# A DMA queue in the order of events, later inversions, and a lead of 14 units for the score maxima

**Profiler page.** The page is one execution under the profiler, slowest core; times in us unless marked ns, Lnnn a source line. Parts: engine busy times, 40 slices in busy tenths (PEclk is TensorE's granted clock), DMA queues, the critical chain, the costliest instruction groups (busy, mean ns, idle before and its releaser), DMA issues. The chain is left out here.

```text
span 1503.0 us, 24542 instructions
## 1 busy us (share of the span) xinstructions
PE 1389.0 (92%) x8330; PEld 1127.9 (75%) x8330; DVE 879.6 (59%) x1696; ACT 681.5 (45%) x1106; POOL 361.8 (24%) x354
## 2 busy tenths in 40 slices
PE   6899999699999999999999899999978988997894
PEld 4555444588888888888888777888867876787783
DVE  6689786755555555555555744444446647655555
ACT  4267566243444344434443355555543344454431
POOL 0101222311122112211221312333340035633100
PEclk9789787889999999999999999999999969999996
DMA  8712320112111111111110013555523133433000
GB/s 284 206 30 40 79 41 16 61 53 63 42 42 42 63 42 42 42 63 42 42 43 27 15 35 78 142 136 142 146 77 120 57 114 102 132 104 99 24 1 28
DMA packets 60805, 111.11 MB, mean 74 GB/s; under 512 B 11959, under 2 KB 31865, under 8 KB 59849
## 3 DMA queue, kind: packets, MB, share of 16 engines
q1 hardware_dynamic: 58873, 105.20, 24.4%
q0 software_dynamic: 1872, 5.13, 1.0%
HBM read 91.04 MB, written 19.10 MB: 73 GB/s over the span
## 5 line engine op out<-in xcount | busy, mean ns | idle before, releaser
L1273 DVE TENSOR_TENSOR hidden_l<-silu_l,up_l 128x512 f32<-128x512 f32 x128 | 88.0, 688 | 220.5 <-ACT silu_l L1211 220.5
L1211 ACT ACTIVATE silu_l<-gate_l 128x512 f32<-128x512 f32 x128 | 76.6, 599 | 309.3 <-PE up_l L77 309.3
L838 DVE TENSOR_REDUCE maxima<-a_scores 128x1 f32<-128x512 f32 x256 | 160.9, 680 | 38.4 <-PE a_scores L788 38.1
L813 ACT ACTIVATE probs<-b_scores 128x1024 f32<-128x1024 f32 x128 | 131.0, 1025 | 71.9 <-PE b_scores L748 71.9
L1244 POOL TENSOR_TENSOR gu_lo_l<-gu_raw_l,gu_hi_l 128x1024 fp32r<-128x1024 f32 x31 | 74.4, 2399 | 298.3 <-ACT gu_hi_l L1203 298.3
L77 PE MATMUL out_l<-dn_hi_l,h_lo_l 128*128 128x256 f32 x512 | 144.9, 283 | 0.0
L76 PE MATMUL out_l<-dn_lo_l,h_hi_l 128*128 128x256 f32 x512 | 144.9, 283 | 0.0
L75 PE MATMUL out_l<-dn_hi_l,h_hi_l 128*128 128x256 f32 x512 | 144.7, 283 | 0.0
L1297 DVE SCALAR_TENSOR_TENSOR x_sb<-out_l,cw,x_sb 128x256 f32<-128x256 f32 x256 | 109.0, 478 | 22.4 <-PE out_l L77 18.1
L1279 DVE TENSOR_TENSOR h_lo_l<-hidden_l,h_hi_l 128x512 fp32r<-128x512 f32 x128 | 102.1, 797 | 3.2
L75 PE MATMUL gate_l<-xnT_hi_n,gu_hi_l 128*128 128x512 f32 x256 | 101.1, 395 | 2.3 <-DVE xnT_lo_n L192 2.3
(11 more groups left out here) (527 smaller groups left out, 3539.9 us busy)
## 6 DMA issues: line engine op xcount, KB each, us to landing
gu_raw_l<-w_units SPq DMA_DIRECT2D x32, 512.0 KB, 3.9
spread_l<-cw_rows SPq DMA_DIRECT2D x64, 256.0 KB, 3.8
dn_raw_l<-w_units SPq DMA_DIRECT2D x32, 256.0 KB, 2.6
k_stack<-k_stacks SPq DMA_DIRECT2D x16, 384.0 KB, 6.2
staged_l<-w_experts SPq DMA_DIRECT2D x24, 256.0 KB, 2.7
up_raw_l<-w SPq DMA_DIRECT2D x40, 128.5 KB, 3.3
dn_raw_l<-w SPq DMA_DIRECT2D x40, 128.0 KB, 2.0
k_stacks<-kq_parts SPq DMA_DIRECT2D x8, 512.0 KB, 4.1
```

Of the source, the lines that this page charges most:

```text
L813: act.activation(probs[u % 4][:, :, :], b_scores[:, u % 2, :, :], ACT.Exp, scale=SCALE).then_inc(exp_done, 1)
L838: dve.tensor_reduce(maxima[k // 16][:, row, kh:kh + 1], a_scores[:, (AU * r + k) % A_BANKS, :], X, ALU.max).then_inc(a_read, 1)
L1211: act.activation(silu[:, q % 2, :], gate[:, q % 2, :], ACT.Silu).then_inc(silu_done, 1)
L1273: dve.tensor_tensor(hidden[:, q % 2, :], silu[:, q % 2, :], up[:, q % 2, :], ALU.mult).then_inc(hidden_done, 1)
```

**Old kernel.**

| | before |
|---|---|
| median of 3 runs | 1516.91 us (1505.22 to 1525.0) |
| profiled execution, own time | 1504.83 us |
| profiled execution, span | 1503.0 us |
| mean granted TensorE clock | 0.935 of full speed |
| TensorE (PE) busy | 1389.0 us, 92% |
| VectorE (DVE) busy | 879.6 us, 59% |
| ScalarE (ACT) busy | 681.5 us, 45% |
| GpSimd (POOL) busy | 361.8 us, 24% |

**Task.**

```python
EMB, HEADS = (256, 16)
HEAD_DIM = EMB // HEADS
q = _linear(x, Wq, bq).reshape(B, S, HEADS, HEAD_DIM).transpose(0, 2, 1, 3)
k = _linear(y, Wk, bk).reshape(B, -1, HEADS, HEAD_DIM).transpose(0, 2, 1, 3)
v = _linear(y, Wv, bv).reshape(B, -1, HEADS, HEAD_DIM).transpose(0, 2, 1, 3)
score = jnp.einsum('bhqd,bhkd->bhqk', q, k) / jnp.sqrt(jnp.float32(HEAD_DIM))
weights = jax.nn.softmax(score, axis=-1)
attn = jnp.einsum('bhqk,bhkd->bhqd', weights, v)
attn = attn.transpose(0, 2, 1, 3).reshape(B, S, EMB)
return _linear(attn, Wo, bo)
```

**Change tried.** Three things. The tiles for the maxima run LEAD = 14 units ahead and not 16: 28 tiles stand before the first unit and not 32, and the last four tiles of a round are issued in the first two units of that same round. The queue issues its transfers in another order; the stacks and the gathering of the sums now stand between the store and the load of the maxima of half 1, and the trip of the inverses stands around the store of the next half 0. The inversion of the sums of round r - 2 stands after tile 12 of round r on VectorE, where that of r - 3 stood before tile 0; normalising and the splitting of the output weights on GpSimd come two rounds earlier.

```diff
--- before.py
+++ after.py
@@ -583,7 +583,8 @@
     SCALE = float(HD) ** -0.5
     A_BANKS, BLOCK = 3, 32
     ROWS_OF = HALVES * HG
-    CONSTANTS_AT = 9
+    CONSTANTS_AT, INVERT_AT = 9, 12
+    LEAD = 14
     with ExitStack() as ctx:
         def sb(name, shape, dt=F32):
             return ctx.enter_context(nc.sbuf_tensor(name, shape, dt))
@@ -660,26 +661,24 @@
                 sp.dma_start(o.w_raw[:, :, :], d["wo0"]).then_inc(o.loaded, 16)
                 sp.dma_start(o.spread[:, :], d["spread"]).then_inc(o.loaded, 16)
                 sp.dma_start(o.bv[:, :], d["bv0"]).then_inc(o.loaded, 16)
+                store_max(0, 0)
+                load_max(0, 0)
                 for r in range(NR):
-                    store_max(r, 0)
-                    load_max(r, 0)
-                    if r >= 2:
-                        sp.wait_ge(avs_done, r)
-                        gather_sums(sp, g, r - 2)
-                    if r >= 3:
-                        store_inverse(r - 3)
                     store_max(r, 1)
+                    if r >= 1:
+                        sp.wait_ge(avs_done, r + 1)
+                        if r + 2 < NR:
+                            load_stacks(sp, g, r + 2)
+                        gather_sums(sp, g, r - 1)
                     load_max(r, 1)
-                    if r >= 3:
-                        load_inverse(r - 3)
-                    if r >= 1 and r + 2 < NR:
-                        sp.wait_ge(avs_done, r + 1)
-                        load_stacks(sp, g, r + 2)
-                sp.wait_ge(avs_done, NR)
-                gather_sums(sp, g, NR - 2)
-                for r in range(NR - 3, NR - 1):
-                    store_inverse(r)
-                    load_inverse(r)
+                    if r >= 1:
+                        store_inverse(r - 1)
+                    if r + 1 < NR:
+                        store_max(r + 1, 0)
+                    if r >= 1:
+                        load_inverse(r - 1)
+                    if r + 1 < NR:
+                        load_max(r + 1, 0)
 
             @block.gpsimd
             def _(pool):
@@ -724,14 +723,14 @@
                                      g.v0[r // GROUPS][:, r % GROUPS, :, :].rearrange("p t (h e) -> p t h e", h=HG)).then_inc(v_aug_done, 1)
                     pool.wait_ge(v_aug_done, r + 1)
                     negate(r, 1)
+                    if r == 0:
+                        split_on_pool(pool, o.w_raw, o.w_hi, o.w_lo, o.loaded, o.split_done, 48)
                     if r == 2:
-                        split_on_pool(pool, o.w_raw, o.w_hi, o.w_lo, o.loaded, o.split_done, 48)
-                    if r >= 4:
                         for i, count in enumerate(g.all_stores):
                             pool.wait_ge(g.parts_stored[i], count)
-                        normalise(r - 4)
-                for r in range(NR - 4, NR - 1):
-                    normalise(r)
+                    if r >= 2:
+                        normalise(r - 2)
+                normalise(NR - 2)
 
             @block.tensor
             def _(pe):
@@ -766,10 +765,14 @@
 
                     nxt = (buf + 1) % 3
                     for u in range(BU):
-                        if not last:
-                            if u == 0:
+                        ahead = u + LEAD - BU
+                        if ahead < 0:
+                            for k in (2 * (u + LEAD), 2 * (u + LEAD) + 1):
+                                a_tile(r, buf, k)
+                        elif not last:
+                            if ahead == 0:
                                 pe.wait_ge(stacks_loaded[nxt], LOADS * uses)
-                            for k in (2 * u, 2 * u + 1):
+                            for k in (2 * ahead, 2 * ahead + 1):
                                 a_tile(r + 1, nxt, k)
                         b_unit(r, buf, u)
                         if u >= 2:
@@ -792,7 +795,7 @@
                 pe.sem_inc(av_done, 4)
                 pe.sem_inc(avs_done, 1)
                 pe.wait_ge(stacks_loaded[0], LOADS)
-                for k in range(AU):
+                for k in range(2 * LEAD):
                     a_tile(0, 0, k, first=True)
                     if k % 2 == 1 and 4 + k // 4 < VALUE_TILES:
                         half_value_tile(pe, g, value_banks, 4 + k // 4, k // 2 % 2)
@@ -855,17 +858,16 @@
                     dve.reciprocal(o.sums[:, r, :], o.sums[:, r, :]).then_inc(o.inverse_done, 1)
 
                 for r in range(NR):
-                    if r >= 3:
-                        invert(r - 3)
                     for k in range(AU):
                         tile_max(r, k)
                         if k == 2 and r >= 1:
                             turn_max(r - 1, 1)
+                        if k == INVERT_AT and r >= 2:
+                            invert(r - 2)
                         if k == 18:
                             turn_max(r, 0)
                 turn_max(NR - 1, 1)
                 constants.start(dve)
-                invert(NR - 3)
                 constants.round_rhs(dve)
                 invert(NR - 2)
                 constants.add_context(dve)
```

**Effect.** The kernel now needs 3.4% more time.

| | before | after |
|---|---|---|
| median | 1519.93 us of 4 runs (1505.22 to 1525.0) | 1560.03 us of 4 runs (1553.59 to 1576.0) |
| profiled execution, own time | 1504.83 us | 1561.85 us |
| profiled execution, span | 1503.0 us | 1559.8 us |
| mean granted clock | 0.935 | 0.904 |
| PE, DVE, ACT, POOL busy | 1389.0, 879.6, 681.5, 361.8 us | 1425.5, 882.2, 682.0, 361.5 us |

The changed kernel is slower: ratio 1.034, 95% interval 1.026 to 1.043. The ratio of the two medians in the table is only 1.026, at the lower end of that interval; two later sets of runs of the kernel before had medians of 1508.48 and 1507.25 us, and against these 1560.03 us is 1.034 and 1.035. So the loss is 40 us by this table, some 52 us by the later sets, and 57 us between the two profiled executions. The forecast was 1,528 us with 1,507 to 1,547 as the range.

A forecast was written before the change was run, and what follows sets the result against it. VectorE's maxima and TensorE were taken to share the bound of the attention stage. A 28 us loss, less some 2, 3 and about 12 us returned, gave net +11 us on 1,517: 1,528 us, range 1,507 to 1,547.

The forecast's parts named there:

- The clock: Attention stage of layer 0: about 12 us returned, since a TensorE that pauses should be held at the half clock less.
- The pauses: Late maxima in the attention stage: an estimated 3 us at half 1 and 1 us at half 0, times 7: 28 us.
- the landing of the load: Load of the maxima from DRAM: issue and landing together an estimated 2.5 us.
- the chain: Half 1, last maximum through DRAM to its use: about 13 us, 5 us short at full clock, nothing at half clock.
- The waits for gathered sums: Attention stage: 3 us of waits returned, as the gathered sums now come later in the order.
- The 2 us of the prologue: Before the first unit of the attention stage: some 2 us returned, as four tiles fewer stand there.
- The rival: Landing stacks do not hold the maxima back, the clock gives more: no stall at half 1, 1,500 us; no separate chance.

The follow-up runs named there:

- run 14: Not a follow-up run: words of "the tiles run 14 units ahead", the changed kernel's lead of 14 in place of 16.

**Why the prediction was wrong.**

**The main cause.** The change made the kernel slower (1560.03 against 1519.93 us, ratio on record 1.034, where 1,528 us were forecast) because TensorE now stands for up to 6.8 us at the middle of a round (one batch and 4 heads, in two halves of 256 queries), waiting for the maxima of the second half, and because it then works on at the half clock. Between the profiled executions, 57 us apart, the pauses are a good third of the loss and the half clock is nearly two thirds. The maxima are late because their load stands in the queue behind the loads of the stacks (queries and keys of a later round, 1.1 MB) and the gathering of the sums, and because the tiles run 14 units ahead and not 16. With the loads of the stacks alone moved behind the load of the maxima, the changed kernel took 1536.97 us, against 1508.48 us of the kernel before in the same set (1.017), so that one place in the queue is about half of the loss. With only the lead cut to 14 in the kernel before, it took 1525.27 us (1.012). With all of the change but a lead of 16, it took 1537.36 us (1.018); but there the maxima were in time, and another wait took their place, told below.

**The clock was given the wrong sign; this step failed.** The prediction reckoned with about 12 us returned by the clock, "since a TensorE that pauses should be held at the half clock less". The traces show the reverse: by the accounting below the clock cost about 40 us. In it, idle is the stage's length less TensorE's busy time; the time at the half clock is 2 x (1 - granted clock) of the length, as there are only two levels; and each us of it costs 0.42 us, since a unit of the scores (a sixteenth of a round) takes 2.16 us there and 1.25 us at the full clock. Times are of one profiled execution of each kernel, from the first exponentials to the last.

| kernel | stage, us | clock | idle | at half clock | more than before: idle + 0.42 x half clock | measured |
|---|---|---|---|---|---|---|
| before | 196.7 | 0.83 | 8 | 67 | | |
| changed | 253.3 | 0.68 | 32 | 162 | 23 + 40 = 63 | 57 |
| lead 14 alone | 212.0 | 0.79 | 14 | 89 | 6 + 9 = 15 | 15 |
| changed, lead 16 | 247.0 | 0.69 | 27 | 153 | 19 + 36 = 55 | 50 |
| changed, stacks later | 236.5 | 0.73 | 24 | 128 | 16 + 26 = 42 | 40 |
| changed, inversion at tile 16 | 257.5 | 0.67 | 34 | 170 | 26 + 43 = 69 | 61 |
| before, with a pause of 1 to 3 us a round | 248.5 | 0.66 | 21 | 169 | 13 + 43 = 56 | 52 |

The sum is 2 to 8 us too large in five rows and exact in one; idle time at the half clock is counted in both of its terms. That pauses bring the half clock was shown by the kernel before with ScalarE holding TensorE up once in a round and nothing else changed: 20 us of pauses, 45 us more in all, and the clock of the stage at 0.66 in place of 0.83. The trace of the kernel before held the sign already: behind a wait of 1.52 us for the maxima it was at the half clock, with TensorE busy (timeline, then windows):

```profile
164.76 0.79 PE L748 MATMUL b_scores<-q_stack,k_stack 50*128 50x256 f32 x4 [1.52 <-DMA q_stack<-max_rows]
```

```profile
157.00:163.00 6.00, 6.00 (x70) 3.08 (x66) 6.00 (x11) 4.84 (x5) 0.00 (x0) 1.00 0.41 68
163.00:169.00 6.00, 3.85 (x20) 1.90 (x18) 2.38 (x7) 1.31 (x2) 4.87 (x7) 0.63 0.04 4
169.00:175.00 6.00, 6.00 (x41) 2.76 (x42) 3.35 (x7) 3.67 (x4) 0.48 (x1) 0.50 0.01 2
```

**The pauses came out near their size, in part by luck.** 28 us were reckoned, as 7 rounds of 3 us for the second half and 1 us for the first. The trace of the changed kernel has 30.4 us of waits of TensorE for the maxima, and idle time grew by 23 us; but 27.3 us of the waits are for the second half, in six rounds, and only 3.1 us for the first, where 21 and 7 were reckoned. At the full clock the second half lost up to 6.8 us and not 5, and at the half clock, where nothing was to be lost, one wait was 2.03 us. The term that was too small is the landing of the load: from its issue to the scores 5.0 us passed where 2.5 were reckoned, and the chain took 14.7 us and not 13. Both parts that were named, the issues of the stacks ahead of the load and their bytes ahead of its bytes, are real: about 2 us each, by the kernel with the stacks moved.

**The waits for gathered sums were to return 3 us, and did not.** VectorE waited 13.6 us for them before and 22.0 us after. The inversion came later in the order, but the gathering came behind the stacks. This miss cost nothing here: with the inversion moved on to tile 16, VectorE's wait was 1.4 us and the kernel took 1561.98 us, as TensorE's wait for the maxima stood in the same place. With the lead at 16 it is this wait (27.2 us) that holds TensorE: it stood 22.7 us, in five waits of up to 5.6 us, for VectorE to empty the banks of the maxima tiles. A lead of 16 with a later inversion was not run.

**The 2 us of the prologue** can't be seen. The first exponentials began at 76.5 us in the changed kernel and at 73.2 us before, but in all the traces the kernels with 28 tiles ahead began them at 72.3 to 76.6 us and those with 32 tiles at 72.5 to 75.9 us; the changed kernel had TensorE at the half clock in 49 to 73 us (0.50, against 0.71 before).

**The rival** that was named, no stall and 1,500 us, needed transfers that the stacks do not hold back; after the change, the gathered sums took 5.2 us (median) from issue to landing, where they had taken 1.7. The Trainium skill has this as the order of a ring ("DMA: Bandwidth & Descriptors", section "Queues, rings and completion order"): on each DMA engine the descriptors of a queue are consumed in ring order. The trace agrees: with the stacks moved behind them, the gathered sums landed in 1.7 us (median) again.

**Left open.** Work put in place of the pause in the changed kernel, at the middle of each round, raised the clock in the stage from 0.68 to 0.79, but the kernel took 1558.92 us, since the work took 22.6 us itself and the first half's maxima then came late. TensorE's idle time was 33 us there, against 32 us without that work, so idle time alone does not set the clock. Nor does every fall of the clock need a long pause: in the kernel before it fell to 0.50 in 199 to 205 us behind two waits of 0.49 and 0.36 us. So at the full clock, where six units last 7.5 us, less than the chain, the clock's share can't be had back by itself. How much of it a repair of both chains would return was not tried.

**What to carry to other kernels.**

Count what a transfer must pass in its queue, in issues and in bytes: a small load on the critical chain belongs ahead of the large ones, even if the large ones could start earlier. Reckon slack at the full clock, where it is shortest; a pipeline that misses there can lose twice, by the pause itself and by the half clock behind it. And when two waits end at the same moment, move only one of them before naming the cause.

**What the runs showed of the hardware.**

- A pause of 2.94 us of TensorE, once in a round, was followed by 12 us at a clock of 0.50, with TensorE busy all that time (181 to 193 us in the kernel with the inserted pause). Eight pauses, 20 us in all, took the stage from 0.83 to 0.66.
- Pauses of like length did not all end alike: one of 2.42 us, behind filling work, left the clock at 1.00, while one of 2.67 us in the kernel with the stacks moved was followed by the half clock within 2 us. The stays at the half clock differ too: in the changed kernel with a lead of 16, TensorE was busy from 69 to 117 us without a gap, and the clock was 0.50 all that time. The runs do not say what decides.
- In the queue, gathers of 2 KB each took 5.2 us (median) from issue to landing behind 1.1 MB of stacks, and 1.7 us ahead of them.
- Clock and slack balanced each other: in the kernel with the stacks moved, a chain of 10.6 us fits into six units at the half clock (13 us), where nothing waited for the maxima; at the full clock (7.5 us) it does not fit, TensorE pauses, and the half clock returns. This settled into rounds of 30.6 to 30.8 us, five in a row, where a unit's time at the full clock alone would give 20 us.
